# Inverse root by Newton steps on VectorE, shorter lags and a new order of the last twelve tiles in a sparse graph-attention kernel

## The chip, the cores and the metric

The kernel runs on one core of a Trainium2 chip. The metric is device time in microseconds, the median of three runs. A core has five engines that run their own instruction streams in order and meet at semaphores: TensorE (PE in the profile), VectorE (DVE), ScalarE (ACT), GpSimd (POOL) and SyncE (SP). Sixteen DMA engines are shared by the queues of SP, ACT and POOL.

## The reference, cut to what matters

There are N = 8192 nodes with 128 features. The adjacency matrix has 8192 x 8192 int32 entries (268 MB), of which about one in 2,000 is set, some four neighbours a row.

```python
Wh = h @ W
e = leaky_relu(Wh @ a[:F] + (Wh @ a[F:]).T, 0.2)
attention = softmax(where(adj > 0, e, -9e15), axis=1)
g = elu(attention @ Wh)
y = x + g
out = (y - mean(y)) / sqrt(var(y) + 1e-5)
```

## The kernel before

At the start the kernel computes a table with a row for each node (Wh scaled by its attention factor, the factor, and a second one) and stores it to DRAM. After that it has 64 tiles (NT) of 128 destination nodes. The index `it` runs over the tiles and `c` over four quarters (CH) of a tile; the name (it, c) below is a place in that double loop.

For each tile the work is this. SP loads 4 MB of the adjacency in two transfers of 2 MB (`adj_ring`, four slots; a slot is free when the sign activations that read it are done). ScalarE's `sign` turns a quarter into a bf16 mask (`mask_ring`, four quarters). TensorE's `packed` multiplies the mask by powers of two, so that a row's set bits become 512 numbers in PSUM. VectorE's `words` takes the 16 largest of them.

From there on the work is done in batches of tiles: thirteen fours (`FOURS`, tiles 0 to 51), then pairs and singles. `latest[b]`, called L in this text, is the last tile of batch b. VectorE's `decode` turns words into neighbour indices: up to five "near" ones a row, which GpSimd gathers from the table with one indirect DMA each for 128 rows (line 407), and a list of the rest. The rest is compacted over the rows of the tile: TensorE's `offsets`, VectorE's `positions`, TensorE's `compact`, VectorE's `listed`, and one "far" gather a tile (line 413). So a four has 20 near and 4 far gathers. GpSimd issues them in batch order, near and then far. VectorE's `weights` waits for the near rows and scales them; `spreads` waits for the far rows and builds a matrix that brings them back to their destinations. TensorE's `product(n, t)` sums a tile in PSUM: five matmuls with the identity, and one with the spread matrix. In the first tile of a batch they wait for `weights` and for `spreads`:

```python
if t == local[n].start:
    pe.wait_ge(s_mac, n + 1)
...
if t == local[n].start:
    pe.wait_ge(s_spread, n + 1)
```

VectorE's `inverse` (one over the sum of the weights), ScalarE's `elu` (exp and relu), VectorE's `joined` (elu, residual, mean and variance), ScalarE's `sqrt_var`, VectorE's `scaled` (reciprocal and shift) and ScalarE's `normed` (output, and its store) follow. The last two batches are put out by VectorE and stored by SP.

The order on each engine is written out by hand: a step of batch b stands at a fixed number of tiles after L, its lag. Before, a four has these places. VectorE: decode in iteration L, positions L+1, listed L+2, weights and spreads L+5, inverse L+7, joined L+8, scaled L+9. TensorE: offsets at (L+1, 1), compact (L+2, 2), products from (L+6, 2) to (L+7, 1). ScalarE: elu at (L+8, 1), sqrt_var (L+9, 3), normed (L+10, 1). The last twelve tiles are five pairs and two singles with places of their own.

## Time and profile before

| | |
|---|---|
| median of three runs | 792.78 us (789.75 to 792.96) |
| profiled execution | 789.61 us |
| its span, first to last instruction | 787.6 us |
| busy, share of the span | ACT 77%, DVE 54%, POOL 54%, PE 45% |
| chain that ended last | DMA adj_ring<-adj_t 52%, ACT mask_ring L435 15% |
| mean DMA rate over the span | 380 GB/s |

The profile is one execution. The span runs from the first to the last instruction; the profiled execution's own time lies 2.0 us above it. Busy shares are means over a start of some 85 us, a long middle, and an end with few transfers, so the prediction reads stretches and single instructions.

### The profile page before, as it was taken

How to read it: one execution, taken by the hardware profiler on the slowest of the kernel's cores; microseconds unless marked ns; L12 is line 12 of the kernel's file. 1: busy time of each engine (PE TensorE's matmuls, PEld its weight loads, DVE VectorE, ACT ScalarE, POOL GpSimd, SP SyncE). 2: the span in 40 equal slices, each digit the busy share in tenths (PEclk: the TensorE clock that was granted, in tenths of full speed). 3: DMA queues.
4: the chain of work that ended last, by engine and by line, in shares of the span. 5: the costliest groups of instructions: out<-in, count | busy, mean ns of one | idle time of the engine just before them, and what ended most of it. 6: DMA issues, size and time to landing. Idle time of an engine off the chain costs nothing.

```text
span 787.6 us, 16460 instructions
## 1 busy us (share of the span) xinstructions
PE 355.8 (45%) x6364; PEld 310.3 (39%) x6364; DVE 422.0 (54%) x1730; ACT 609.8 (77%) x543; POOL 426.3 (54%) x403
## 2 busy tenths in 40 slices
PE   5941323527262543536262443727263453654342
PEld 5931213516161433526161442626152342553242
DVE  4583335282543728274553729264462757645785
ACT  2895676887888888797988879796989888779543
POOL 1010567557372856647373856737373777545670
PEclk9955555756565575757566565656556575675657
DMA  8999999999999999999999999999999999999310
GB/s 346 428 378 430 420 405 407 406 420 406 419 406 414 413 408 413 408 418 406 415 412 406 413 406 414 408 413 408 408 412 408 416 402 401 415 391 333 118 42 23
DMA packets 36016, 299.58 MB, mean 380 GB/s; under 512 B 9434, under 2 KB 11498, under 8 KB 18912
## 3 DMA queue, kind: packets, MB, share of 16 engines
q1 hardware_dynamic: 20448, 272.90, 84.4%
q0 software_dynamic: 12896, 21.54, 8.0%
q10 hardware_dynamic: 2592, 4.06, 1.4%
q8 instruction: 50, 0.82, 0.4%
q14 instruction: 30, 0.25, 0.1%
HBM read 298.32 MB, written 8.45 MB: 390 GB/s over the span
## 4 chain that ended last, share of the span: by engine, by line
DMA 52%; ACT 20%; DVE 12%; issue 9%; PE 6%; ACTq 0%; DVEq 0%
DMA adj_ring<-adj_t 52%; ACT mask_ring L435 15%; PE psum L1115 2%; PE psum L1084 1%; ACT L444 1%; PE psum L1069 1%; ACT agg L445 1%; DVE left L614 1%; ACT y_out L461 1%; DVE word L612 1%; DVE word L617 1%; DVE stats L803 1%; ACT expd L444 1%; ACT x_turn L473 1%; DVE res L798 1%
## 5 line engine op out<-in xcount | busy, mean ns | idle before, releaser
L435 ACT ACTIVATE mask_ring<-adj_ring,half 128x2048 bf16<-128x2048 int32 x256 | 498.6, 2000 | 121.0 <-DMA adj_ring<-adj_t 114.1
L407 POOL DMA_INDIRECT vals<-table,nbr_i x320 | 356.4, 1114 | 252.5 <-DVE nbr_i L666 126.1
L1084 PE MATMUL psum<-pack,mask_ring 128*128 128x8 bf16 x4096 | 147.5, 168 | 360.6 <-ACT mask_ring L435 360.2
L1084 PEld LDWEIGHTS psum<-pack,mask_ring 128*128 128x128 bf16 x4096 | 130.8, 103 | 398.8 <-ACT mask_ring L435 392.6
L612 DVE MAX8 word<-psum 128x8 f32<-128x512 f32 x64 | 44.4, 693 | 318.3 <-PE psum L1084 318.1
L1115 PE MATMUL psum<-vals,ident 128*128 128x129 f32 x640 | 114.6, 340 | 12.2 <-ACT agg L445 8.1
L1115 PEld LDWEIGHTS psum<-vals,ident 128*128 128x128 f32 x640 | 102.0, 245 | 12.6 <-issue 8.2
L413 POOL DMA_INDIRECT vals<-table,over_i x64 | 64.1, 1002 | 41.8 <-DVE over_i L746 20.9
L766 DVE TENSOR_TENSOR vals<-vals,wgt 128x2580 f32<-128x2580 f32 (+2 forms) x20 | 46.3, 2317 | 0.7
L617 DVE MAX8 word<-left 128x8 f32<-128x512 f32 x64 | 44.5, 695 | 2.2
L614 DVE MATCH_REPLACE8 left<-word,psum 128x512 f32<-128x512 f32 x64 | 43.6, 681 | 0.0
L444 ACT ACTIVATE expd<-psum,rden 128x128 f32<-128x128 f32 x64 | 24.2, 378 | 20.6 <-DVE rden L789 20.1
L461 ACT ACTIVATE y_out<-res,shift,rstd 128x128 f32<-128x128 f32 x62 | 25.6, 480 | 9.2 <-DVE shift L817 8.8
L1079 PE MATMUL psum<-bias_rhs,one_row 1*128 1x512 bf16 x64 | 32.4, 507 | 0.0
L1118 PE MATMUL psum<-vals,spread 128*128 128x129 f32 x128 | 29.6, 319 | 0.0
L1100 PE MATMUL psum<-entry,onehot 128*128 128x6 bf16 x704 | 27.9, 167 | 1.3 <-DVE onehot_x L731 1.3
L392 POOL DMA_DIRECT2D table<-vals x4 | 2.4, 593 | 48.2 <-DVE vals L604 48.2
L1118 PEld LDWEIGHTS psum<-vals,spread 128*128 128x128 f32 x128 | 24.6, 238 | 0.0
L445 ACT ACTIVATE agg<-psum,rden 128x128 f32<-128x128 f32 x64 | 24.4, 382 | 0.0
L1100 PEld LDWEIGHTS psum<-entry,onehot 128*128 128x128 bf16 x704 | 23.9, 104 | 1.4 <-DVE onehot_x L731 1.4
L1103 PE MATMUL psum<-entry,onehot_x 128*128 128x6 bf16 x512 | 22.8, 167 | 0.0
L563 DVE COPY vals<-psum 128x390 f32<-128x390 f32 (+1 forms) x22 | 12.1, 552 | 16.8 <-PE psum L1069 16.8
(132 smaller groups left out, 464.3 us busy)
## 6 DMA issues: line engine op xcount, KB each, us to landing
adj_ring<-adj_t SPq DMA_DIRECT2D x127, 2048.0 KB, 18.3
vals<-table,nbr_i POOLq DMA_INDIRECT x320, 7.0
table<-vals POOLq DMA_DIRECT2D x4, 1040.0 KB, 21.6
x_all<-x SPq DMA_DIRECT2D x8, 512.0 KB, 6.5
out<-y_out ACTq DMA_DIRECT2D x13, 256.0 KB, 11.3
adj_ring<-adj_t SPq DMA_DIRECT2D x2, 1024.0 KB, 10.4
vals<-table,over_i POOLq DMA_INDIRECT x64, 6.8
out<-y_out ACTq DMA_DIRECT2D x5, 128.0 KB, 1.8
```

Source lines behind the costliest of these rows:

```text
L407: nc.gpsimd.indirect_dma_start(out=found[:, k, t, s, :], out_offset=None, in_=table, in_offset=bass.IndirectOffsetOnAxis(ap=nbr_i[:, k, t, ...
L413: nc.gpsimd.indirect_dma_start(out=found[:, k, t, ND, :], out_offset=None, in_=table, in_offset=bass.IndirectOffsetOnAxis(ap=over_i[:, k, ...
L435: nc.scalar.activation(mask_ring[:, n % RM].rearrange("p q i -> p (q i)"), adj_ring[:, m % RA, n % DS * CJ:(n % DS + 1) * CJ].rearrange("p ...
L444: nc.scalar.activation(expd[:, g2, t, :], sum_at(n, t)[:, 0:F], ACT.Exp, scale=rden[:, g2, t, 0:1])
L612: nc.vector.max(out=word[:, t, 0:8], in_=rows).then_inc(s_top, 1)
L614: nc.vector.match_replace(out=left[:, :], in_to_replace=word[:, t, 0:8], in_values=rows, imm_value=FLOOR).then_inc(s_seen, 1)
L617: nc.vector.max(out=word[:, t, 8:16], in_=left[:, :]).then_inc(s_top, 1)
L766: nc.vector.tensor_tensor(found[:, g2, ts, 0:ND, 0:FV], found[:, g2, ts, 0:ND, 0:FV], wgt[:, ts, :].unsqueeze(3).to_broadcast([P, T, ND, FV]),
L1084: op = nc.tensor.matmul(psum[:, it % 4, at:at + WJ], mask_ring[:, n % RM, q, :], pack[:, :], start=False, stop=True, skip_group_check=True)
L1100: nc.tensor.matmul(rows, onehot[:, t, NA - 1 - s:NA - 1 - s + P], entry[:, t, s, :], start=(s == 0), stop=False)
L1115: nc.tensor.matmul(sum_at(n, t), ident[:, :], found[:, g2, t, s, 0:FV], start=(s == 0), stop=False)
L1118: op = nc.tensor.matmul(sum_at(n, t), spread[:, g2, t, :], found[:, g2, t, ND, 0:FV], start=False, stop=True)
```

## The change

The batches of the last twelve tiles become four pairs and four singles (21 batches in all instead of 20). The fours' steps get other places: positions in iteration L, listed L+1, weights and spreads L+3, inverse L+5, joined and scaled L+6 on VectorE; compact at (L+1, 3) and products from (L+4, 1) to (L+5, 0) on TensorE; elu at (L+6, 1) and normed at (L+7, 2) on ScalarE. The square root on ScalarE goes; `scaled` computes the inverse root on VectorE from a shifted bit pattern and three Newton steps, 13 small operations that each wait for the one before. The order of the last twelve tiles is written anew on three engines, two of the singles get PSUM banks of their own (`own_bank`), and the flag's transpose uses another bank. In the new numbering batch 12 is the last four, 13 to 16 are the pairs (tiles 52 to 59), 17 to 20 the singles; NB is 21.

```diff
-    batches += [[t, t + 1] for t in range(TG * FOURS, NT - 2, 2)] + [[NT - 2], [NT - 1]]
+    batches += [[t, t + 1] for t in range(TG * FOURS, NT - TG, 2)] + [[t] for t in range(NT - TG, NT)]
...
+        own_bank = {NB - 3: 2, NB - 1: 0}
+
         def sum_at(n, lt):
 
-            if n == NB - 1:
-                return psum[:, 0, 0:FV]
+            if n in own_bank:
+                return psum[:, own_bank[n], 0:FV]
             return psum[:, 5 + lt // 2, (lt % 2) * FV:(lt % 2 + 1) * FV]
...
-            def sqrt_var(n):
-                ts, g2 = local[n], group[n] % 2
-                act.wait_ge(s_var, n + 1)
-                nc.scalar.activation(sdev[:, g2, ts, :], moments[:, g2, ts, 1:2], ACT.Sqrt, bias=eps_sb[:, :]
-                                     ).then_inc(s_sd, 1)
...
-                    for b in range(FOURS):
-                        if (it, c) == (latest[b] + 8, 1):
+                    for b in range(FOURS - 1):
+                        if (it, c) == (latest[b] + 6, 1):
                             elu(b)
-                        if (it, c) == (latest[b] + 9, 3):
-                            sqrt_var(b)
-                        if (it, c) == (latest[b] + 10, 1):
+                        if (it, c) == (latest[b] + 7, 2):
                             normed(b)
+                    if (it, c) == (NT - 7, 2):
+                        elu(NB - 9)
...
+            elu(NB - 5)
             elu(NB - 4)
+            elu(NB - 3)
+            normed(NB - 6)
+            elu(NB - 2)
             normed(NB - 5)
-            elu(NB - 3)
-            elu(NB - 2)
-            elu(NB - 1)
-            sqrt_var(NB - 4)
-            sqrt_var(NB - 3)
-            sqrt_var(NB - 2)
-            sqrt_var(NB - 1)
             normed(NB - 4)
             normed(NB - 3)
+            elu(NB - 1)
...
             def scaled(n):
 
-                ts, g2 = local[n], group[n] % 2
-                dve.wait_ge(s_sd, n + 1)
-                nc.vector.reciprocal(rstd[:, g2, ts, :], sdev[:, g2, ts, :]).then_inc(s_rstd, 1)
-                dve.wait_ge(s_rstd, n + 1)
+
+
+
+                ts, g2, r0 = local[n], group[n] % 2, 13 * n
+                dve.wait_ge(s_var, n + 1)
+                nc.vector.tensor_scalar(var[:, ts, :], moments[:, g2, ts, 1:2], EPS, None, ALU.add).then_inc(s_root, 1)
+                dve.wait_ge(s_root, r0 + 1)
+                nc.vector.tensor_scalar(root_i[:, ts, :], var[:, ts, :].bitcast(I32), 1, None,
+                                        ALU.logical_shift_right).then_inc(s_root, 1)
+                nc.vector.tensor_scalar(var_h[:, ts, :], var[:, ts, :], -0.5, None, ALU.mult).then_inc(s_root, 1)
+                dve.wait_ge(s_root, r0 + 2)
+                nc.vector.tensor_scalar(root[0][:, ts, :].bitcast(I32), root_i[:, ts, :], -1.0, float(0x5F3759DF),
+                                        ALU.mult, ALU.add).then_inc(s_root, 1)
+                for k in range(3):
+                    y, y2 = root[k][:, ts, :], rstd[:, g2, ts, :] if k == 2 else root[k + 1][:, ts, :]
+                    dve.wait_ge(s_root, r0 + 4 + 3 * k)
+                    nc.vector.tensor_tensor(root_t[:, ts, :], y, y, ALU.mult).then_inc(s_root, 1)
+                    dve.wait_ge(s_root, r0 + 5 + 3 * k)
+                    nc.vector.tensor_tensor(root_u[:, ts, :], root_t[:, ts, :], var_h[:, ts, :],
+                                            ALU.mult).then_inc(s_root, 1)
+                    dve.wait_ge(s_root, r0 + 6 + 3 * k)
+                    nc.vector.scalar_tensor_tensor(out=y2, in0=root_u[:, ts, :], scalar=1.5, in1=y, op0=ALU.add,
+                                                   op1=ALU.mult).then_inc(s_root, 1)
+                dve.wait_ge(s_root, r0 + 13)
                 if n < NB - 2:
                     nc.vector.scalar_tensor_tensor(out=shift[:, g2, ts, :], in0=moments[:, g2, ts, 0:1], scalar=-1.0,
                                                    in1=rstd[:, g2, ts, :], op0=ALU.mult, op1=ALU.mult
...
             for it in range(NT):
                 words(it)
-                for b in range(FOURS):
-                    if latest[b] + 9 == it:
+                for b in range(FOURS - 1):
+                    if latest[b] + 5 == it:
+                        inverse(b)
+                    if latest[b] + 6 == it and it < NT - 11:
+                        joined(b)
                         scaled(b)
-                for b in range(FOURS):
-                    if latest[b] + 5 == it:
+                    if latest[b] + 3 == it:
                         weights(b)
                         spreads(b)
-                    if latest[b] + 2 == it:
+                for b in range(FOURS):
+                    if latest[b] + 1 == it:
                         listed(b)
-                for b in range(FOURS):
-                    if latest[b] + 7 == it:
-                        inverse(b)
                     if latest[b] == it:
                         decode(b)
-                    if latest[b] + 1 == it:
                         positions(b)
                 if it == NT - 11:
+                    decode(NB - 8)
+                    joined(NB - 10)
+                    scaled(NB - 10)
...
+                if it == NT - 7:
+                    weights(NB - 7)
                     decode(NB - 6)
-                if it == NT - 8:
+                    inverse(NB - 8)
+                    spreads(NB - 7)
+                    joined(NB - 9)
...
+                if it == NT - 5:
+                    weights(NB - 6)
                     decode(NB - 5)
-                    weights(NB - 7)
-                    spreads(NB - 7)
-                if it == NT - 6:
-                    weights(NB - 6)
                     spreads(NB - 6)
+                    joined(NB - 7)
+                    scaled(NB - 7)
                     positions(NB - 5)
...
+                if it == NT - 2:
+                    positions(NB - 3)
+                    decode(NB - 2)
                     inverse(NB - 5)
-                    decode(NB - 3)
-                    scaled(NB - 7)
-                    joined(NB - 6)
-                    positions(NB - 3)
-                if it == NT - 2:
                     listed(NB - 3)
-                    decode(NB - 2)
-                    scaled(NB - 6)
-                    joined(NB - 5)
-                    positions(NB - 2)
-                    weights(NB - 4)
                     spreads(NB - 4)
-                for b in range(FOURS):
-                    if latest[b] + 8 == it:
-                        joined(b)
+                    weights(NB - 3)
             n = NB - 1
+            positions(n - 1)
+            decode(n)
+            inverse(n - 3)
...
+            spreads(n - 2)
+            joined(n - 4)
             positions(n)
-            inverse(n - 3)
-            listed(n)
-            weights(n - 2)
-            spreads(n - 2)
+            inverse(n - 2)
             weights(n - 1)
             spreads(n - 1)
+            listed(n)
             joined(n - 3)
-            inverse(n - 2)
+            joined(n - 2)
+            scaled(n - 5)
             inverse(n - 1)
+            scaled(n - 4)
             weights(n)
+            scaled(n - 3)
             spreads(n)
-            joined(n - 2)
             joined(n - 1)
+            scaled(n - 2)
             inverse(n)
+            scaled(n - 1)
             flags()
             joined(n)
-            scaled(n - 3)
-            scaled(n - 2)
-            scaled(n - 1)
             scaled(n)
             dve.wait_ge(s_ft, 1)
-            nc.vector.tensor_reduce(wide[:, :], psum[0:1, 2, 0:P], AX.X, ALU.max).then_inc(s_flag, 1)
+            nc.vector.tensor_reduce(wide[:, :], psum[0:1, 3, 0:P], AX.X, ALU.max).then_inc(s_flag, 1)
...
-                    for b in range(NB - 1):
+                    for b in range(FOURS):
                         if (it, c) == (latest[b] + 1, 1):
                             offsets(b)
-                        if (it, c) == (latest[b] + 2, 2) and b < NB - 3:
+                        if (it, c) == (latest[b] + 1, 3):
                             compact(b)
-                    for b in range(FOURS):
-                        if (it, c) in ((latest[b] + 6, 2), (latest[b] + 6, 3)):
-                            product(b, c - 2)
-                        if (it, c) in ((latest[b] + 7, 0), (latest[b] + 7, 1)):
-                            product(b, c + 2)
+                        if (it, c) in ((latest[b] + 4, 1), (latest[b] + 4, 2), (latest[b] + 4, 3)):
+                            product(b, c - 1)
+                        if (it, c) == (latest[b] + 5, 0):
+                            product(b, 3)
...
             n = NB - 1
-            product(n - 3, 2)
-            product(n - 3, 3)
+            offsets(n - 1)
+            product(n - 3, 0)
+            compact(n - 1)
+            product(n - 2, 1)
             offsets(n)
             compact(n)
-            product(n - 2, 0)
-            product(n - 2, 1)
             product(n - 1, 2)
             product(n, 3)
             pe.wait_ge(s_low, 12)
-            nc.tensor.transpose(psum[0:1, 2, 0:P], f_one[:, :], ident[:, :]).then_inc(s_ft, 1)
+            nc.tensor.transpose(psum[0:1, 3, 0:P], f_one[:, :], ident[:, :]).then_inc(s_ft, 1)
```

## Rows read from the trace of the kernel before

**Rows 1.** Stretches: busy us and instructions per engine, TensorE clock, DMA share, GB/s
```profile
500.00:600.00 100.00, 47.73 (x892) 41.93 (x891) 48.04 (x184) 83.72 (x67) 61.94 (x57) 0.60 1.01 409
700.00:730.00 30.00, 15.13 (x281) 13.50 (x278) 18.75 (x85) 24.32 (x26) 12.30 (x12) 0.66 0.95 358
730.00:740.00 10.00, 1.02 (x34) 0.84 (x32) 7.84 (x56) 4.00 (x8) 6.79 (x7) 0.75 0.43 142
```

**Rows 2.** Sign activations (line 435) until 100 and until 700 us
```profile
L435 ACT ACTIVATE mask_ring<-adj_ring,half x27: 1985/1987/2055, 23.7 to 98.2; 128x2048 bf16<-128x2048 int32 x27
...
L435 ACT ACTIVATE mask_ring<-adj_ring,half x241: 1984/2001/2055, 23.7 to 698.3; 128x2048 bf16<-128x2048 int32 x121
```

**Rows 3.** Timeline of ScalarE from 720 us: start, duration, instruction, idle before it
```profile
721.20 7.68 ACT L435 ACTIVATE mask_ring<-adj_ring,half 128x2048 bf16<-128x2048 int32 x4
735.58 0.88 ACT L461 ACTIVATE y_out<-res,shift,rstd 128x128 f32<-128x128 f32 x2 [6.69 <-DVE shift L817]
...
750.61 3.90 ACT L435 ACTIVATE mask_ring<-adj_ring,half 128x2048 bf16<-128x2048 int32 x2 [0.47 <-ACT y_out L461]
...
754.71 1.28 ACT L444 ACT_TABLE_LOAD   x1
```

**Rows 4.** Timeline of GpSimd: gathers of batches 0, 1 and 12
```profile
84.67 1.09 POOL L407 DMA_INDIRECT vals<-table,nbr_i  x1 [30.01 <-DMA table<-mean_row]
...
114.75 0.99 POOL L413 DMA_INDIRECT vals<-table,over_i  x1 [0.30 <-issue]
118.51 1.00 POOL L407 DMA_INDIRECT vals<-table,nbr_i  x1 [2.77 <-DVE nbr_i L666]
...
611.48 1.00 POOL L407 DMA_INDIRECT vals<-table,nbr_i  x1 [10.81 <-DVE nbr_i L666]
...
644.40 1.00 POOL L413 DMA_INDIRECT vals<-table,over_i  x1 [0.31 <-issue]
```

**Rows 5.** Far gathers (line 413) from 500 to 680 us
```profile
L413 POOL DMA_INDIRECT vals<-table,over_i x19: 992/997/1102, 506.8 to 679.8; - x19
...
DMA to landing us min/median/max: 6.4/6.9/7.4
```

**Rows 6.** Far gathers (line 413) from 735 us on
```profile
L413 POOL DMA_INDIRECT vals<-table,over_i x4: 995/997/1216, 747.0 to 768.3; - x4
...
DMA to landing us min/median/max: 2.4/2.6/3.3
```

**Rows 7.** Timeline of VectorE: words of tile 51, weights and spreads of batch 11
```profile
607.02 0.70 DVE L612 MAX8 word<-psum 128x8 f32<-128x512 f32 x1 [10.41 <-PE psum L1084]
...
619.03 0.18 DVE L759 TENSOR_TENSOR wgt_all<-vals,gam 128x20 f32<-128x20 f32 x1
...
622.22 0.16 DVE L775 TENSOR_TENSOR over_w<-over_gam,vals 128x4 f32<-128x4 f32 x1
622.42 1.11 DVE L779 TENSOR_SCALAR spread<-iota_row,over,over_w 128x128 f32<-128x128 f32 x4
```

**Rows 8.** Timeline of TensorE: products of batch 11 with packing quarters between
```profile
629.97 0.64 PE L1118 MATMUL psum<-vals,spread 128*128 128x129 f32 x2
...
630.87 2.14 PE L1115 MATMUL psum<-vals,ident 128*128 128x129 f32 x10
...
633.49 0.55 PE L1084 MATMUL psum<-pack,mask_ring 128*128 128x8 bf16 x16
```

**Rows 9.** Timeline of VectorE at the end: words of tile 63, inverse roots, last output
```profile
755.18 0.70 DVE L612 MAX8 word<-psum 128x8 f32<-128x512 f32 x1 [0.71 <-PE psum L1084]
...
778.80 0.17 DVE L814 RECIPROCAL rstd<-sdev 128x2 f32<-128x2 f32 x1
779.00 0.16 DVE L817 SCALAR_TENSOR_TENSOR shift<-moments,rstd 128x2 f32<-128x2 f32 x1
779.08 0.16 DVE L814 RECIPROCAL rstd<-sdev 128x2 f32<-128x2 f32 x1
...
780.00 0.35 DVE L824 TENSOR_SCALAR y_out<-res,moments,rstd 128x128 f32<-128x128 f32 x1
```

More of the change, by code:

```diff
@@ L163, in gat_norm @@
         moments = sb("moments", [P, 2, TG, 2])
-        sdev = sb("sdev", [P, 2, TG, 1])
+        sdev = sb("sdev", [P, 1, 1])
+        var = sb("var", [P, TG, 1])
+        var_h = sb("var_h", [P, TG, 1])
+        root_i = sb("root_i", [P, TG, 1], I32)
+        root_t = sb("root_t", [P, TG, 1])
+        root_u = sb("root_u", [P, TG, 1])
+        root = [sb(f"root{k}", [P, TG, 1]) for k in range(3)]
         rstd = sb("rstd", [P, 2, TG, 1])
@@ L315, in sum_den @@
                         den[:, g2].rearrange("p (b t) o -> p b t o", b=2))
[L316 removed]
+            bank = psum[:, own_bank.get(n, 5 + ts.start // 2), 0:size[n] * FV]
             return bank.rearrange("p (t f) -> p t f", f=FV)[:, :, F:FV], den[:, g2, ts, :]
@@ L859, in _ @@
+                if it == NT - 10:
+                    positions(NB - 8)
+                    weights(NB - 9)
+                    listed(NB - 8)
+                    spreads(NB - 9)
+                if it == NT - 9:
                     decode(NB - 7)
-                if it == NT - 10:
+                    weights(NB - 8)
+                if it == NT - 8:
                     positions(NB - 7)
-                if it == NT - 9:
+                    inverse(NB - 9)
+                    spreads(NB - 8)
@@ L880, in _ @@
                 if it == NT - 4:
                     inverse(NB - 6)
-                    joined(NB - 7)
+                    decode(NB - 4)
+                    listed(NB - 5)
+                    joined(NB - 6)
+                    positions(NB - 4)
                     weights(NB - 5)
-                    spreads(NB - 5)
-                    positions(NB - 4)
                 if it == NT - 3:
                     listed(NB - 4)
-                    inverse(NB - 5)
-                    decode(NB - 3)
@@ new lines, in _ @@
+                        if (it, c) == (latest[b] + 5, 0):
+                            product(b, 3)
+                    if (it, c) == (NT - 10, 3):
+                        offsets(NB - 8)
+                    if (it, c) == (NT - 9, 0):
+                        compact(NB - 8)
+                    if (it, c) == (NT - 8, 3):
+                        offsets(NB - 7)
+                    if (it, c) == (NT - 7, 1):
+                        compact(NB - 7)
+                    if (it, c) == (NT - 7, 2):
+                        product(NB - 8, 0)
@@ new lines, in _ @@
+                    if (it, c) == (NT - 7, 3):
+                        product(NB - 8, 1)
+                    if (it, c) == (NT - 6, 1):
+                        product(NB - 7, 2)
+                    if (it, c) == (NT - 6, 2):
+                        product(NB - 7, 3)
+                    if (it, c) == (NT - 6, 3):
+                        offsets(NB - 6)
+                    if (it, c) == (NT - 5, 1):
+                        compact(NB - 6)
+                    if (it, c) == (NT - 4, 0):
+                        product(NB - 6, 0)
@@ L1155, in _ @@
+                    if (it, c) == (NT - 4, 1):
+                        product(NB - 6, 1)
+                    if (it, c) == (NT - 4, 2):
+                        offsets(NB - 5)
+                    if (it, c) == (NT - 3, 0):
+                        compact(NB - 5)
                     if (it, c) == (NT - 3, 2):
-                        product(NB - 5, 0)
+                        offsets(NB - 4)
                     if (it, c) == (NT - 3, 3):
-                        product(NB - 5, 1)
+                        compact(NB - 4)
```

60 lines of the change are left out of this document (27 added, 33 removed).

## Prediction

> **What bounds the kernel now.** I read the stretches first. From 500 to 600 us the 16 DMA engines are busy all the time (share 1.01, 409 GB/s) while no compute engine passes 84 of 100 us; from 700 to 730 us the share falls to 0.95, from 730 to 740 to 0.43 [rows 1]. So there is a stream, which ends near 734 (0.43 of those ten us), and behind it a tail of 53 us. The pace of the stream comes from the count of sign activations: 27 by 98.2 us, 241 by 698.3, so 214 of them, or 107 loads of 2 MB, in 600.1 us: 5.61 us a load, 44.9 us for a batch of four tiles (eight loads) [rows 2].
>
> Then the end of the stream. The last two signs run from 750.61 to 754.5, some 20 us after the last load landed, because ScalarE is in order and sat 6.69 us before an output activation that waited for VectorE's shift, and shorter times at other such places [rows 3]. In the new order ScalarE has no such wait ahead of its last ten signs.
>
> Last I read GpSimd, because every lag that the change shortens is a lag behind its gathers. A four issues 20 near and 4 far gathers: for tiles 48 to 51 the first starts at 611.48 and the last at 644.40, 32.92 us later; batch 0's take from 84.67 to 114.75 [rows 4]. A far gather lands 6.9 us after its issue while the stream runs, 2.6 us once it is over [rows 5, 6]. So the last row of a four lands 39.8 us after its first gather. Before, nobody waits for that: weights and spreads stand five iterations after the batch's last tile.
>
> **The four's new lags: a closed chain.** weights(b) and spreads(b) move from iteration L+5 to L+3 (L is the batch's last tile), the four products from L+6 to (L+4, 1), (L+4, 2), (L+4, 3) and (L+5, 0). Tile L+4 is the last tile of batch b+1. On VectorE words(L+4) and decode(b+1) now stand behind spreads(b), and on TensorE the packing of the last two quarters of tile L+4 stands behind product(b, 0), which waits for spreads(b). GpSimd gets the indices of b+1 only from decode(b+1). So the gathers of b+1 can't start before those of b have landed; before, decode(b+1) came first. One turn of this loop:
> - start of words(L) to the first gather: 607.02 to 611.48, 4.46 us [rows 4, 7]
> - first to last gather issue: 32.92 [rows 4]
> - landing of the last: 6.9 [rows 5]
> - spreads(b), its first operation to the end of its fourth spread: 622.22 to 623.53, 1.31 [rows 7]
> - TensorE: last matmul of product(b, 0) and one packing quarter, 629.97 to 630.87, 0.90; product(b, 1) 2.3 (2.14 plus its last matmul); one more quarter 0.55: 3.8 [rows 8]
>
> The sum is 49.4 us, against 44.9 us of stream. weights(b) is not in it: the near rows land four far gathers, some 5 us, earlier, and it takes 3.2 (619.03 to 622.22) [rows 7]. The loop, not the stream, sets the pace. That offsets, positions, compact and listed come up to one iteration earlier costs nothing: the far gathers that need them are issued 28 us after the first near one.
>
> What is queued behind the wait: all later tiles on VectorE, TensorE's packing, then ScalarE's signs (the mask ring holds four quarters, two loads, 11.2 us) and then SP's loads (four slots, of which about three are outstanding, 17 us). So the stream itself feels nothing until the lag is near 28 us, and then it stops for the difference in every four. The order by which I count is therefore GpSimd's first gather of each batch, G. G(0) = 84.67 stays, as it waits for the table. Before, G(1) is 118.51 [rows 4]; after, 114.75 + 6.9 + 1.31 + 3.8 + 4.46 = 131.2. Eleven turns later G(12) = 131.2 + 11 x 49.4 = 675, against 611.5: 63 us late.
>
> Bounds of a turn. The landing is the term that may move: the stream will be idle for about 5 of 49 us. The idle time falls right after spreads(b), when the ring is full and no sign has yet freed a slot; in the last 8 us of a gather train one or two loads are still on their way. So I take 6.9; the other end is 2.6 [rows 6], which gives 45.1. Slow gathers and a late packing could add 1.5 us: 51.
>
> The Trainium skill (DMA: Bandwidth & Descriptors, Anatomy of one DMA) gives about 2.0 us plus the bytes at 436 GB/s for a DMA issued from GpSimd, which is an estimate of 2.15 us for one gather of 128 rows. By that a turn would be 44.6 us, the stream's own pace. The trace agrees with it after the stream (2.6) and not beside it (6.9), and beside it is where the fours are. The same page (Rules for kernel authors) says to issue a DMA early and wait for it late; the shorter lags do the opposite: spreads of the batch before started at 622.22 [rows 7], its last landing was near 606.4 (611.5 - 44.9 + 39.8), so 15.8 us were to spare, and two iterations take 22.4.
>
> **The inverse root.** Removed: a square root on ScalarE and two table loads (1.28 us each [rows 3]) a batch. In the fours ScalarE waits for the stream or the loop anyway, so I cost that at nothing. Added on VectorE: 13 small operations in place of one reciprocal. Two dependent ones start 0.20 us apart (778.80, 779.00), an independent one 0.08 behind (779.08) [rows 9]; none of the new ones is in the trace, so the bounds are 1.0 us and 2.7. Nearly all are dependent: 2.4 us with the shift, 2.1 more than now. In the fours it hides in VectorE's idle half (busy 48 of 100 us [rows 1]); without that cover it would be 2.1 us of a 45 us turn. At the end nothing covers it.
>
> **The last twelve tiles.** Counted from g = G(12). spreads(12) is done at g + 41.1, words(55) starts at g + 45 after two products. GpSimd alone needs 96 gathers at 1.37 us (32.92 + 1 over 24, slow ones included): g + 132. In the new order it waits in between: decode(15) stands behind weights(14), which waits for a landing, so near(15) starts 7 us after far(14) (landing 6.9, weights of a pair 1.8, indices 2.2, less three gathers on GpSimd); the same at decode(16), 6 us; far(18) waits for listed(18) behind a pair of products, 6.5; three shorter ones, 5. That is 24.5 us, and the last gather is issued at g + 155. Bounds: 15, if landings fall to 2.6 at once, and 33, if each wait also stops the packing.
>
> By then words(63) has long started (g + 138), and VectorE itself is the bound. From its words(63) at 755.18 to the last y_out at 780.00 it now takes 24.8 us [rows 9], some 1.7 of them idle. The new list from that point has six inverse roots (6 x 2.4 in place of 5 x 0.27, +13.1) and, for a pair's weights, spreads and joined, those of singles (about -1.2): 35 us. So the last y_out starts at g + 173 and the end follows 7.6 us later as now (780.00 to 787.6): g + 181. Before, the end is g + 176.
>
> So the span is 675 + 181 = 856 us. The profiled execution has 2.0 us around its span (789.6 against 787.6); its 789.6 lies 0.4% under the median of the runs. 858 us by the sum; I say 857. ScalarE's free run through the last ten signs, the new PSUM banks and the flag's transpose in another bank cost nothing: the data wait in the ring by then.
>
> **The rivals.**
> (B) The loop closes but its landing shrinks to 2.6 us once the stream has gaps: the first three turns at 49.4, when the buffers still take up the lag, eight at 45.1: G(12) = 640, tail 178, 820 us. For it: the 2.6 of the tail. Against: a load is nearly always on its way when the last far gather is issued.
> (C) The other side. The loop doesn't bind: it decides at 44.9 us, 4.5 less than my sum, which needs both the short landing and a quicker TensorE step. Then the signs run freely, the last ends near 738, words(63) starts at 739, and with 35 + 7.6 the span ends at 782, 784 us in all. For it: the waits in [rows 3] are real, and the new ScalarE order has none of them. Against: each term of the loop is a row of its own.
> (D) The fours keep up with the stream but the pairs' waits stand: 611.5 + 181 + 2 = 795 us, about the time now.
>
> **How the numbers follow.** The likeliest (A, the sum above) gets 0.70, B 0.16, C 0.08, D 0.06. A's own range is 838 to 873: a turn between 48 and 50.5 us, a tail between 174 and 188. The range that holds 8 in 10 reaches to B: 815 to 873. A measurement here tells about 0.5% from no change: faster 0.08 (C), same 0.05 (most of D), slower 0.87.
>
> **What would show it.** Right: first gathers of the fours some 49 us apart instead of 44.8; VectorE waiting for gathered rows before weights and spreads, a wait that the profile has nowhere now; DMA share near 0.9 in the middle with an idle gap in every four; square root and table loads gone; the end VectorE's, with rows of 128x1 operations 0.2 us apart. Wrong: first gathers still 44.8 us apart (C, D), or landings of far gathers near 2.6 in the middle (B).

## The result, and the profile after

The changed kernel takes 834.81 us (833.24 to 836.54, 4 runs) where the kernel before took 791.26 on the same chip: a ratio of 1.0555, 95% interval 1.0519 to 1.0591. The forecast was 857 us, slower, with a range from 815 to 873. The profiled execution has a span of 831.2 us. On most chips the times of the kernel before fall into two groups, near 789.5 and near 793 us; its profile is one of the lower group, so differences of 3 us or less between a median and that profile mean little.

The page of the kernel after, its throughput in 40 slices of 20.8 us and its chain of work that ended last, and the throughput of the kernel before in 40 slices of 19.7 us:

```profile
GB/s 348 428 386 429 411 411 410 400 421 364 423 354 399 355 396 384 364 415 343 416 352 403 337 375 421 350 425 364 401 357 393 407 275 410 410 410 377 39 34 20
...
POOL 28%; issue 26%; DVE 19%; DMA 15%; PE 9%; ACT 1%; POOLq 1%; DVEq 0%; ACTq 0%
```

```profile
GB/s 346 428 378 430 420 405 407 406 420 406 419 406 414 413 408 413 408 418 406 415 412 406 413 406 414 408 413 408 408 412 408 416 402 401 415 391 333 118 42 23
```

Before, more than half of that chain was loads (DMA 52%); now the transfers in it are 15%, nearly all of them far gathers (11%) and the table (4%), and GpSimd, whose gathers the loads used to cover, leads. ("issue" is time in which the engine waited for nothing that the profile shows.) The throughput dips to 337 to 364 GB/s in every second or third slice of the middle, where the kernel before stays between 401 and 420. A stretch of 500 us in the middle:

```profile
100.00:600.00 500.00, 223.01 (x3955) 191.50 (x3956) 258.78 (x1022) 361.34 (x289) 255.15 (x253) 0.57 0.97 386
```

The stream runs at 386 GB/s and its share is 0.97; the kernel before has 410 and 1.01 in the same stretch (409 and 1.01 in the 100 us of [rows 1]). GpSimd's first near gathers give the pace (start, duration, instruction, idle before it):

```profile
84.70 1.09 POOL L414 DMA_INDIRECT vals<-table,nbr_i  x1 [30.21 <-DMA table<-mean_row]
...
130.34 1.00 POOL L414 DMA_INDIRECT vals<-table,nbr_i  x1 [14.61 <-DVE nbr_i L663]
...
319.52 1.00 POOL L414 DMA_INDIRECT vals<-table,nbr_i  x1 [16.56 <-DVE nbr_i L663]
...
349.59 0.99 POOL L420 DMA_INDIRECT vals<-table,over_i  x1 [0.30 <-issue]
...
367.14 1.00 POOL L414 DMA_INDIRECT vals<-table,nbr_i  x1 [16.56 <-DVE nbr_i L663]
...
652.53 1.00 POOL L414 DMA_INDIRECT vals<-table,nbr_i  x1 [16.28 <-DVE nbr_i L663]
```

Batch 0 starts as before (84.67 [rows 4]), batch 1 at 130.34 in place of 118.51, batch 12 at 652.53 in place of 611.48. Eleven turns in 522.19 us are 47.47 us each, above the 44.9 of the stream. Inside the turn that starts at 319.52, VectorE shows the new waits in brackets:

```profile
349.37 0.19 DVE L756 TENSOR_TENSOR wgt_all<-vals,gam 128x20 f32<-128x20 f32 x1 [1.44 <-DMA vals<-table,nbr_i]
...
349.83 2.85 DVE L763 TENSOR_TENSOR vals<-vals,wgt 128x2580 f32<-128x2580 f32 x1
...
356.88 0.17 DVE L772 TENSOR_TENSOR over_w<-over_gam,vals 128x4 f32<-128x4 f32 x1 [4.20 <-DMA vals<-table,over_i]
357.08 1.12 DVE L776 TENSOR_SCALAR spread<-iota_row,over,over_w 128x128 f32<-128x128 f32 x4
362.68 0.70 DVE L609 MAX8 word<-psum 128x8 f32<-128x512 f32 x1 [4.49 <-PE psum L1112]
...
366.20 0.17 DVE L663 CAST nbr_i<-nbr 128x16 uint32<-128x16 f32 x1
```

This is the loop that was forecast, step by step: the train of gathers from 319.52 to 349.59 (30.07 us), the last one's landing until spreads can start (356.88: 7.29), spreads (until 358.20: 1.32), TensorE's product and packing quarters until words(L+4) (362.68: 4.48), words and decode until GpSimd has the next indices (367.14: 4.46). They add up to 47.62. Over the whole run VectorE waits 42.0 us before `over_w` and 37.4 us before `wgt_all` for gathered rows, waits that do not occur in the kernel before.

The end of the kernel after, on VectorE, answers to [rows 9]:

```profile
789.08 0.69 DVE L609 MAX8 word<-psum 128x8 f32<-128x512 f32 x1
...
822.46 0.15 DVE L814 TENSOR_SCALAR var<-moments 128x1 f32<-128x1 f32 x1
...
824.76 0.34 DVE L841 TENSOR_SCALAR y_out<-res,moments,rstd 128x128 f32<-128x128 f32 x1
```

From the words of tile 63 to the last output it is 35.7 us (24.8 before), and the span ends 6.4 us after that.

### The profile page after: what moved, and what is told of

Its sections match the earlier page's. It is cut to its first block, busy times and chain, and to the rows that moved or that the text cites. A ratio compares the mean times of both kernels' runs of the same rounds, so it can differ in the third digit from the quotient of the medians.

```text
span 831.2 us, 16723 instructions
## 1 busy us (share of the span) xinstructions
PE 375.6 (45%) x6365; PEld 325.1 (39%) x6365; DVE 472.4 (57%) x2031; ACT 565.7 (68%) x494; POOL 397.3 (48%) x403
## 4 chain that ended last, share of the span: by engine, by line
POOL 28%; issue 26%; DVE 19%; DMA 15%; PE 9%; ACT 1%; POOLq 1%; DVEq 0%; ACTq 0%
POOL vals L414 23%; DMA vals<-table,over_i 11%; POOL vals L420 5%; PE psum L1143 4%; DMA table<-mean_row 4%; DVE spread L776 2%; PE psum L1146 2%; DVE left L611 2%; DVE word L614 2%; DVE word L609 1%; PE psum L1112 1%; PE psum L1097 1%; DVE vals L601 1%; DVE vals L763 1%; DMA vals<-table,nbr_i 1%
## 5 line engine op out<-in xcount | busy, mean ns | idle before, releaser
L414 POOL DMA_INDIRECT vals<-table,nbr_i x320 | 325.2, 1016 | 327.5 <-DVE nbr_i L663 204.3
L1112 PE MATMUL psum<-pack,mask_ring 128*128 128x8 bf16 x4096 | 142.7, 168 | 246.2 <-ACT mask_ring L442 246.2
L609 DVE MAX8 word<-psum 128x8 f32<-128x512 f32 x64 | 44.6, 696 | 225.9 <-PE psum L1112 225.9
L1143 PE MATMUL psum<-vals,ident 128*128 128x129 f32 x640 | 128.8, 370 | 73.1 <-DVE vals L763 71.8
L1143 PEld LDWEIGHTS psum<-vals,ident 128*128 128x128 f32 x640 | 114.1, 271 | 74.9 <-DVE vals L763 73.6
L420 POOL DMA_INDIRECT vals<-table,over_i x64 | 66.3, 1036 | 34.0 <-issue 18.4
L1146 PE MATMUL psum<-vals,spread 128*128 128x129 f32 x128 | 35.5, 369 | 40.7 <-DVE spread L776 40.6
L1146 PEld LDWEIGHTS psum<-vals,spread 128*128 128x128 f32 x128 | 26.9, 260 | 45.6 <-DVE spread L776 45.6
L772 DVE TENSOR_TENSOR over_w<-over_gam,vals 128x4 f32<-128x4 f32 (+2 forms) x21 | 3.4, 162 | 42.2 <-DMA vals<-table,over_i 42.0
L756 DVE TENSOR_TENSOR wgt_all<-vals,gam 128x20 f32<-128x20 f32 (+2 forms) x21 | 3.7, 177 | 37.4 <-DMA vals<-table,nbr_i 37.4
## 6 DMA issues: line engine op xcount, KB each, us to landing
adj_ring<-adj_t SPq DMA_DIRECT2D x127, 2048.0 KB, 11.2
```

Source lines behind the costliest of these rows:

```text
L414: nc.gpsimd.indirect_dma_start(out=found[:, k, t, s, :], out_offset=None, in_=table, in_offset=bass.IndirectOffsetOnAxis(ap=nbr_i[:, k, t, ...
L420: nc.gpsimd.indirect_dma_start(out=found[:, k, t, ND, :], out_offset=None, in_=table, in_offset=bass.IndirectOffsetOnAxis(ap=over_i[:, k, ...
L609: nc.vector.max(out=word[:, t, 0:8], in_=rows).then_inc(s_top, 1)
L1112: op = nc.tensor.matmul(psum[:, it % 4, at:at + WJ], mask_ring[:, n % RM, q, :], pack[:, :], start=False, stop=True, skip_group_check=True)
L1143: nc.tensor.matmul(sum_at(n, t), ident[:, :], found[:, g2, t, s, 0:FV], start=(s == 0), stop=False)
L1146: op = nc.tensor.matmul(sum_at(n, t), spread[:, g2, t, :], found[:, g2, t, ND, 0:FV], start=False, stop=True)
```

## The experiments

Ratios are to the kernel before, timed on the same chip; the medians of before lay between 791.9 and 793.1 us. Each diff shows the core of an edit: instructions that depend on the one shown (products, inverse, elu, joined, scaled) move with it.

**1. Which part costs what.** The changed kernel with the old lags of the fours; the kernel before with the Newton root alone; the kernel before with the short lags alone.

```diff
 # changed kernel, fours' lags as before
-                    if latest[b] + 3 == it:
+                    if latest[b] + 5 == it:
                         weights(b)
                         spreads(b)
```


> The changed kernel, with only the fours' steps from weights on (weights, spreads, products, inverse, elu, joined, scaled, normed of batches 0 to 11) back at the lags of before; the Newton root, the pairs and singles and their new order stay. Loop theory: with weights at L+5 the gathers of batch b+1 start before those of b have been used, so first gathers of the fours are 44.8 us apart again and batch 12's starts near 611.5; the end follows as in the changed kernel 178.7 us later, so a span near 790 and about 792 us, 43 us less than the changed kernel. Rival (the loss comes from the Newton root on VectorE or from the new order of the last twelve tiles): the time stays above 820 us.

```diff
 # kernel before, root on VectorE (13 operations, as in the changed kernel)
-                dve.wait_ge(s_sd, n + 1)
-                nc.vector.reciprocal(rstd[:, g2, ts, :], sdev[:, g2, ts, :])
+                dve.wait_ge(s_var, n + 1)
+                nc.vector.tensor_scalar(var[:, ts, :], moments[:, g2, ts, 1:2], EPS, None, ALU.add)
...
```


> The kernel before, with only the inverse root moved: 13 small VectorE operations in place of the square root on ScalarE and the reciprocal; all lags and the order of the last tiles as before. Loop theory: the fours hide it, first gathers stay 44.8 us apart and batch 12's starts at 611.5 us; at the end the last four roots stand one behind the other on VectorE, 4 x 2.1 us, less one table load of 1.3 and its square roots 0.5: about 6 us slower, 798 us. Rival (VectorE is what the fours lack): 13 x 2.1 us more, 27 us, so about 818 us.

```diff
 # kernel before, short lags
-                    if latest[b] + 5 == it:
+                    if latest[b] + 3 == it:
                         weights(b)
                         spreads(b)
```


> The kernel before, with only the fours' lags shortened as in the change: weights and spreads at L+3, products from (L+4, 1) to (L+5, 0), inverse L+5, elu (L+6, 1), joined L+6, square root (L+7, 3), scaled L+7, normed (L+8, 1). Square root on ScalarE and the order of the last twelve tiles as before. Loop theory: first gathers of the fours 47.5 us apart as in the changed kernel, batch 12's at 653 us or so, and the old order of the end behind it takes 172 to 180 us: 827 to 835 us. Rival (the shorter lags cost nothing by themselves): 44.8 us apart and 792 us.

Measured: 801.11 us with the old lags (1.0125, 1.0085 to 1.0166); 805.83 with the root alone (1.0183, 1.0138 to 1.0228); 825.95 with the short lags alone (1.0432, 1.0390 to 1.0475). The short lags alone make the loop, without the root and without the new order of the end. GpSimd in that kernel:

```profile
369.50 1.00 POOL L407 DMA_INDIRECT vals<-table,nbr_i  x1 [17.00 <-DVE nbr_i L666]
...
417.49 1.00 POOL L407 DMA_INDIRECT vals<-table,nbr_i  x1 [17.01 <-DVE nbr_i L666]
```

47.99 us from one batch's first gather to the next one's, after a wait of 17 us for indices. That kernel came out 1 us under the range that I expected: its turns are a little longer than 47.5 us, and its end behind batch 12 is shorter, 167.7 us. The old lags brought batch 12 back to 611.59 us, as expected, but not the time to 792: the end behind it took 187.6 us, not the 178.7 that I had taken over from the changed kernel. The root alone cost more than the 6 us that I expected and less than the rival's; experiment 4 takes that up.

**2. Is it a closed loop, or does each tile of lag cost its share?** One tile less than before in place of two, in the kernel before and in the changed one.

```diff
 # kernel before, fours one tile earlier
-                    if latest[b] + 5 == it:
+                    if latest[b] + 4 == it:
                         weights(b)
                         spreads(b)
```


> The kernel before with the fours' lags one tile shorter from the weights on (L+4 in place of L+5; the changed kernel has L+3). Theory 'loop': the weights now stand behind words(L+4) and ahead of decode(b+1), so a turn has no tile of words and no TensorE step in it: train 30.1 to 32.9, landing 7.3, spreads 1.3, decode to first gather about 2.4, together 41 to 44 us, below the stream's 44.8, so the stream still sets the pace: G(12) within 3 us of 611.5 and the time 788 to 797. Rival 'each tile of lag costs its share': half of what two tiles cost (825.95 - 791.9 = 34 us), about 809.

```diff
 # changed kernel, fours one tile later
-                    if latest[b] + 3 == it:
+                    if latest[b] + 4 == it:
                         weights(b)
                         spreads(b)
```


> The changed kernel with the fours' weights and all that follows one tile later (L+4 in place of L+3), nothing else changed. Theory 'loop': the pace falls from 47.5 to about 44 us, G(12) from 652.5 to 611 to 615, and the end 184 to 188 us later: 797 to 804. Rival 'the new order itself costs what the short lags do': over 815.

Measured: 787.15 us (0.9927, 0.9911 to 0.9944) and 801.16 us (1.0112, 1.0087 to 1.0137). Taking away the first tile of lag costs nothing, it even gains 0.7%; taking away the second costs all. The first time is 1 us under the range that I expected, the second inside its own. One turn of the kernel before with one tile less, first GpSimd, then VectorE:

```profile
569.89 1.00 POOL L407 DMA_INDIRECT vals<-table,nbr_i  x1 [13.84 <-DVE nbr_i L666]
...
599.88 0.99 POOL L413 DMA_INDIRECT vals<-table,over_i  x1 [0.30 <-issue]
...
613.76 1.00 POOL L407 DMA_INDIRECT vals<-table,nbr_i  x1 [12.89 <-DVE nbr_i L666]
```

```profile
604.74 0.70 DVE L612 MAX8 word<-psum 128x8 f32<-128x512 f32 x1 [4.71 <-PE psum L1084]
...
607.58 2.85 DVE L766 TENSOR_TENSOR vals<-vals,wgt 128x2580 f32<-128x2580 f32 x1
...
610.34 0.16 DVE L775 TENSOR_TENSOR over_w<-over_gam,vals 128x4 f32<-128x4 f32 x1
...
612.82 0.17 DVE L666 CAST nbr_i<-nbr 128x16 uint32<-128x16 f32 x1
```

No operation of weights and spreads waits for a gather here (no bracket behind them): the words of tile L+4 come first, and by the time they are done the rows are there. In the whole run there is one such wait, of 1.3 us. The last far gather, issued at 599.88, had some 3.7 us to spare, as far gathers land in 6.8 us in this run (median from 500 to 650 us). The turn is 43.87 us here and 44.6 in the mean of eleven, the stream's pace. The forecast's working put 15.8 us of slack against 11.2 for one tile and 22.4 for two; the runs draw the line there. The rule of the Trainium skill (DMA: Bandwidth & Descriptors, Rules for kernel authors) to issue a transfer early and wait for it late agrees: at L+4 the wait costs nothing, at L+3 it sets the pace.

**3. Why the turn was 47.5 and not 49.4.** The gather train was 30.07 us where [rows 4] have 32.92. In the kernel before each of the eleven trains from 130 us on has two slow gathers, mostly of 1.46 and 3.42 us, 2.8 us over the usual 1.00 in all; the changed kernel has three in its twelve trains from there on. The longer ones run beside VectorE's product of gathered rows and weights; one of 1.46 us, at 435.89, runs beside the first operation of `joined`, on 128x512 (0.76 us from 435.74). The experiment runs a second operation of that size over the same rows (the maximum of the rows with themselves, which leaves them as they are).

```diff
+                nc.vector.tensor_tensor(found[:, g2, ts, 0:ND, 0:FV], found[:, g2, ts, 0:ND, 0:FV],
+                                        found[:, g2, ts, 0:ND, 0:FV], ALU.max).then_inc(s_twice, 1)
+                dve.wait_ge(s_twice, n + 1)
                 nc.vector.tensor_tensor(found[:, g2, ts, 0:ND, 0:FV], found[:, g2, ts, 0:ND, 0:FV],
                                         wgt[:, ts, :]...
```


> The kernel before, with one more VectorE operation in each weights: a maximum of the gathered rows with themselves, 2.85 us in a four, which leaves the values as they are. It asks why a train of 24 gathers took 32.9 us before and takes 30.1 in the changed kernel. Theory (VectorE's operation on two tensors in SBUF holds up GpSimd's descriptors for its 2.85 us, and in the changed kernel it falls between two trains): each train grows by another 2.9 us to some 35.7, with one or two gathers of 3.4 us in each more than before. Rival (a gather is slow at fixed places, say where its ring wraps): 32.9 us as before.

The same batch in the kernel before, GpSimd and VectorE:

```profile
440.26 1.00 POOL L407 DMA_INDIRECT vals<-table,nbr_i  x1 [0.30 <-issue]
441.57 3.42 POOL L407 DMA_INDIRECT vals<-table,nbr_i  x1 [0.30 <-issue]
445.29 1.00 POOL L407 DMA_INDIRECT vals<-table,nbr_i  x1 [0.30 <-issue]
```

```profile
441.27 2.85 DVE L766 TENSOR_TENSOR vals<-vals,wgt 128x2580 f32<-128x2580 f32 x1
```

and in the experiment:

```profile
440.52 3.42 POOL L408 DMA_INDIRECT vals<-table,nbr_i  x1 [0.30 <-issue]
444.25 2.58 POOL L408 DMA_INDIRECT vals<-table,nbr_i  x1 [0.30 <-issue]
447.13 1.00 POOL L408 DMA_INDIRECT vals<-table,nbr_i  x1 [0.30 <-issue]
```

```profile
440.23 2.85 DVE L767 TENSOR_TENSOR vals<-vals 128x2580 f32<-128x2580 f32 x1
443.11 2.85 DVE L770 TENSOR_TENSOR vals<-vals,wgt 128x2580 f32<-128x2580 f32 x1
```

A gather that starts under the 2.85 us operation takes 3.42 us in place of 1.00 and ends 0.87 us behind it; with a second operation there is a second slow gather, of 2.58 us, which ends 0.87 us behind that one. That is 1.6 us more, and most trains take 34.4 us in place of 32.8, not the 35.7 that I expected, since the first slow gather runs some way into the second operation. The only run took 794.82 us, half a microsecond above the longest of the kernel before on that chip (794.3): as far as one run shows, the trains have slack in that kernel. In the changed kernel weights(b) comes when the train of b is out and that of b+1 has not begun (349.83 above), so hardly a gather meets it, and one train is 2.85 us shorter. The Trainium skill (SBUF — State Buffer, section on the two separate sides) says that VectorE and GpSimd share a port pair, that of a VectorE operation with two SBUF inputs and a GpSimd operation which reads SBUF the one that starts first holds it for the whole instruction, and that the other is blocked. The rows agree on the gather's side: it ends only behind VectorE's operation. They show no VectorE operation held up by a gather.

**4. The end: the root's length and ScalarE's order.** In the kernel before, ScalarE's first three outputs of the end stand ahead of signs, and two of them wait for VectorE's shift (6.69 us at 735.58 [rows 3], 2.07 at 749.26). One kernel moves them a tile later and keeps the roots on ScalarE; one does the same with the Newton root; one also lets the last group's three batches share one chain of 13 operations.

```diff
 # ScalarE, in the last tiles
                     if (it, c) == (NT - 2, 1):
-                        normed(NB - 7)
                         elu(NB - 5)
...
                     if (it, c) == (NT - 1, 1):
-                        normed(NB - 6)
+                        normed(NB - 7)
...
+            normed(NB - 6)
             elu(NB - 4)
```


> The kernel before (roots on ScalarE, old lags, old end) with one thing moved: ScalarE writes out the last batch of four and the first two pairs one tile later, so that it no longer sits in front of the signs of tiles 62 and 63 waiting for VectorE's shift. Theory 'ring': in the trace before, ScalarE waits 6.69 us at 735.58 and 2.07 us at 749.26 for the shift with signs queued behind, and the words of tiles 60 to 63 come 13 to 15 us apart where the stream gives one in 11.2; the words of tile 63 come some 7 to 10 us earlier than 755.2 and so does the end: 781 us, 777 to 786. Rival 'VectorE's own work sets the end': the same words, no change, 788 to 794.

> The kernel before with the Newton root on VectorE and ScalarE's three outputs one tile later. Root alone gave 805.8. Theory 'ring': of the 14 us of that, the three roots that ScalarE waits for ahead of signs give 7.5 (2.5 each), and they go together with the waits that the kernel before had there; what stays are the four roots in a row after the last tile, about 8: 788 to 796. Rival 'the root is VectorE time wherever it stands': 802 to 808.

```diff
+                if n < NB - 3:
+                    root_of(n, ts)
+                elif n == NB - 3:
+                    root_of(NB - 1, slice(0, TG))
```


> As the run before it (Newton root, outputs one tile later), and the last group's three batches (tiles 60 to 63) share one chain of 13 operations over their four tiles in place of three chains. If the chains in a row after the last tile are on the path, two chains of about 2.5 us fall away: 4 to 6 us less than the run before it. Rival: the path behind the last tile goes by the output's landing or by ScalarE, and the time is that of the run before it, within 2 us.

Measured: 786.62 us with the outputs later (0.9915, 0.9898 to 0.9931); 799.58 with the Newton root as well (1.0077, 1.0060 to 1.0094); 796.58 with the shared chain (1.0035, 1.0023 to 1.0047). So the move of three calls gains 6.5 us by the medians, just short of the range that I expected, and the words of tile 63 come at 752.31 in place of 755.18, 2.9 us earlier and not 7 to 10. ScalarE's waits for the shift are gone from in front of the signs, but now the words of tile 63 start without a wait on VectorE (no bracket at 752.31 below), which is busy 11.31 of the 12.02 us ahead of them: there its own work has become the bound, in part what the rival said. The root costs 13.0 us between the first two of these kernels and 13.9 in experiment 1, with or without those waits: my split of it (7.5 us to ScalarE's order, 8 to the end) was wrong. The ends of the two kernels show where it is, first with ScalarE's roots (ScalarE, then VectorE):

```profile
776.52 0.85 ACT L452 ACTIVATE sdev<-moments,eps_sb 128x2 f32<-128x2 f32 x4
```

```profile
746.98 0.16 DVE L814 RECIPROCAL rstd<-sdev 128x2 f32<-128x2 f32 x1
747.17 0.16 DVE L817 SCALAR_TENSOR_TENSOR shift<-moments,rstd 128x2 f32<-128x2 f32 x1
...
752.31 0.69 DVE L612 MAX8 word<-psum 128x8 f32<-128x512 f32 x1
...
778.04 0.35 DVE L824 TENSOR_SCALAR y_out<-res,moments,rstd 128x128 f32<-128x128 f32 x1
```

then with the Newton root, on VectorE:

```profile
748.04 0.16 DVE L805 TENSOR_SCALAR var<-moments 128x2 f32<-128x2 f32 x1
...
750.41 0.16 DVE L825 SCALAR_TENSOR_TENSOR shift<-moments,rstd 128x2 f32<-128x2 f32 x1
...
755.54 0.69 DVE L600 MAX8 word<-psum 128x8 f32<-128x512 f32 x1
...
782.10 0.14 DVE L805 TENSOR_SCALAR var<-moments 128x2 f32<-128x2 f32 x1
...
784.43 0.16 DVE L825 SCALAR_TENSOR_TENSOR shift<-moments,rstd 128x2 f32<-128x2 f32 x1
...
789.52 0.14 DVE L805 TENSOR_SCALAR var<-moments 128x1 f32<-128x1 f32 x1
...
791.83 0.35 DVE L832 TENSOR_SCALAR y_out<-res,moments,rstd 128x128 f32<-128x128 f32 x1
```

Four square roots are one stretch of 0.85 us on ScalarE. As Newton chains they follow each other on VectorE from 782.10 to 791.83, some 2.4 us each. From the words of tile 63 to the last output it is 36.3 us in place of 25.7, which is 10.6 of the difference; 3.2 us were lost before (755.54 against 752.31). Those are roots too: one stands ahead of the words of tile 62 and one ahead of those of tile 63, where VectorE has no wait that could cover it (the words of tile 61 came 0.9 us earlier in this kernel, which takes some of it back). The second takes 2.37 us to its shift (748.04 to 750.41), where reciprocal and shift take 0.19 (746.98 to 747.17). One chain for three batches took two chains off, and 3.0 us off the median, less than the 4 to 6 expected.

**5. The same in the changed kernel.** The changed kernel with one tile more of lag, and the three Newton steps left out, so that only the first guess of the root is left.

```diff
-                for k in range(3):
...
-                dve.wait_ge(s_root, r0 + 13)
+                dve.wait_ge(s_root, r0 + 4)
```


> The run with the changed kernel at L+4 (801.2 us), with the three Newton steps left out of every root: of the 13 operations the first four stay, so the inverse root is only the first guess. Nine operations of 0.197 us less per root, 1.77 us. After the last words (757.25) that run has six roots, from 773.00 to 792.97, one behind the other with joined and inverse between. If they are on the path to the end, 6 x 1.77 = 10.6 us fall away and perhaps one or two roots' worth before: 788 to 792. If the new order hides them beside products and gathers, 797 to 801.

Measured: 791.02 us (0.9982, 0.9966 to 0.9998), 10.1 less. One root of a pair in either kernel, from its first operation to the shift behind it, and the last output, with the steps and without:

```profile
757.25 0.69 DVE L609 MAX8 word<-psum 128x8 f32<-128x512 f32 x1
...
773.00 0.14 DVE L814 TENSOR_SCALAR var<-moments 128x2 f32<-128x2 f32 x1
...
775.39 0.16 DVE L834 SCALAR_TENSOR_TENSOR shift<-moments,rstd 128x2 f32<-128x2 f32 x1
...
792.97 0.35 DVE L841 TENSOR_SCALAR y_out<-res,moments,rstd 128x128 f32<-128x128 f32 x1
```

```profile
756.16 0.69 DVE L609 MAX8 word<-psum 128x8 f32<-128x512 f32 x1
...
772.16 0.14 DVE L814 TENSOR_SCALAR var<-moments 128x2 f32<-128x2 f32 x1
...
772.74 0.16 DVE L824 SCALAR_TENSOR_TENSOR shift<-moments,rstd 128x2 f32<-128x2 f32 x1
...
782.85 0.35 DVE L831 TENSOR_SCALAR y_out<-res,moments,rstd 128x128 f32<-128x128 f32 x1
```

A root falls from 2.39 to 0.58 us, and from the words of tile 63 to the last output from 35.7 to 26.7: 9.0 us of the 10.6 that I expected of the six roots behind that point. The other 1.6 came back as waits where the roots had stood: 0.83 us for near rows, 0.27 for TensorE, and 0.89 in place of 0.44 for far rows. So the new order of the last twelve tiles does not hide the chains.

**6. What beats both.** The two moves that gained alone, together in the kernel before: fours at L+4, three outputs a tile later.

> The kernel before with the two moves that each gained alone: the fours' lags one tile shorter (L+4), and ScalarE's outputs of the last four and the first two pairs one tile later. If the two gains come from different waits (collisions of a four's weights with the end's VectorE work, and ScalarE's wait for the shift), they add: 793 - 6 - 6.5 = 780 to 783. If both take away the same wait of words behind ScalarE, the second adds nothing: 785 to 788.

Measured: 783.17 us, 0.9886 of before (0.9867 to 0.9905). Of the two gains of 0.85% and 0.73%, 1.14% are left together, 0.44% less than their sum. The profiled executions don't show that overlap: the words of tile 63 come at 752.3 us with each move alone and at 748.1 with both, against 755.2. So that both together gain is clear; how far the two gains overlap is not shown.

## Why the prediction was right, and by how much it was off

- **The loop.** Right in mechanism and in each step. Of the 5.55% lost, the step from L+4 to L+3 is 4.4 (1.0555 against 1.0112 for the changed kernel at L+4). Rival B's short landing did not come: far gathers of the changed kernel still land in 6.8 us (median from 300 to 640 us, rows below), though the stream has gaps now. The estimate of 2.15 us from the Trainium skill (DMA: Bandwidth & Descriptors, Anatomy of one DMA) does not hold beside this stream, before the change or after.

```profile
L420 POOL DMA_INDIRECT vals<-table,over_i x31: 992/997/3368, 299.4 to 635.3; - x31
...
DMA to landing us min/median/max: 6.3/6.8/9.1
```

- **The mis-sized term** is the train, 32.92 us from [rows 4], which contained gathers held up by VectorE's weights. The changed order moves the weights out of the train: 30.07. Landing (7.3 against 6.9) and TensorE (4.5 against 3.8) came out longer, words and decode as forecast (4.46). A turn is 1.9 us shorter than the 49.4 of the sum, and over eleven turns that is 21 of the 24.8 us by which the span is under the forecast's 856. I had allowed for slow gathers as an upper bound of 51 only, and not asked whether the row that I took already had them. Batch 0's train, in the same [rows 4], was the sign: 84.67 to 114.75 is 30.08 us, and it has no slow gather. TensorE's step came out longer at a lower clock: the granted clock is 0.52 from 358.20 to 362.70 us and 0.50 in the 9 us before, of which TensorE was busy 2.97, so about its lower level of 1.2 GHz. The rows that I took [rows 8] lie where it rose (0.50 from 624 to 630 us, 0.69 from 629.9 to 634.1, 1.00 from 634 to 640): the ten matmuls of one product took 2.14 us there and take 2.50 here.
- **The range held by some luck.** The sum's own range, 838 to 873, does not hold the 834.81 that was measured, and the turn of 47.47 lies under its 48 to 50.5. The range that was given reached down to 815 for rival B's sake, a shorter landing, and that is not what shortened the turn.
- **The tail.** Forecast g + 181, measured 831.2 - 652.5 = 178.7; 35 us from the words of tile 63 to the last output, measured 35.7. The words of tile 63 were put at g + 138 without a working, and came at g + 136.6. The price of the six roots was right in kind: with the loop open, the nine operations of the Newton steps are 9.0 us of that stretch and 10.1 of the time. One part is right by two errors that cancel: 33.92 over 24 is 1.41 us, not 1.37, so the sum should have had the last gather some 4 us later than g + 155. It was issued at 806.52, g + 154, since most gathers followed each other in 1.30 us, and GpSimd's waits and slow gathers came to some 30 us, not 24.5.
- **Rivals C and D.** With the loop open (L+4) the changed kernel takes 801.16 us, close to D's 795 and far from C's 784. Batch 12 starts at 616.93 there, not at D's 611.5, and the end behind it takes 182.5 us, close to the forecast's 181. What C built on is real, since taking away the waits of [rows 3] gains 6.5 us in the kernel before. It does not come in the changed kernel: the words of tile 63 start at 757.25 with the loop open and still at 756.16 without the Newton steps, where C had 739 and the kernel before has 755.18. Of the waits for a shift one of 1.11 us (at 722.74) is left just ahead of ScalarE's last ten signs there, but those signs wait for TensorE's packing (5.74 us at 744.78 is the longest). Without the Newton steps the time is within 0.2% of the kernel before.
- **The square root in the fours at no cost:** right. With the root alone, batch 12 still starts near 610 us, and all of the loss is behind it.
- **What the text said would show it.** Pace, waits and the end's chains came as described; the DMA share in the middle fell to 0.97, not to 0.9, as the turn was nearer to the stream's.

Not settled: what holds up the words of tile 63 in the new order was not taken apart. That the new order gains or loses nothing by itself was read only from the kernel without Newton steps, not from one with ScalarE's square root.

## What to carry to other kernels

A lag behind a prefetch can be cut for nothing as long as there is slack. One step further it closed a loop here, because the next prefetch's indices stood behind the wait, and every turn cost what the loop was longer than the stream (47.5 against 44.9 us). So work out the slack from the rows (issue of the last gather, its landing under load, start of its first user) and stop one step short of it. A chain of small dependent operations cost most of its length where its engine was the bound (9.0 of 10.6 us), so share one chain among batches or leave the work on an engine that waits anyway. And before a duration goes into a sum, look at what ran beside it: the change may move that too.

## What the hardware showed that I had not expected

A gather's issue on GpSimd takes 1.00 us, and 3.42 us when it starts 0.3 us into VectorE's 128x2580 operation of 2.85 us with two inputs from SBUF: it ends 0.87 us behind that operation. Moving VectorE's large operations out of a gather train shortened the train from 32.92 to 30.07 us without any change to GpSimd's own work.
